# Three rounded passes for two down products of the second feed-forward block

**Profile.** How to read it: one execution, slowest core, us unless ns; L and a number is a source line. 1 busy time by engine, 2 the same in 40 slices (tenths; PEclk the granted TensorE clock), 3 DMA queues, 4 the chain that set the end, 5 groups by cost and what they waited for, 6 DMA issues and landing times.

```text
span 159.0 us, 2899 instructions; the slowest of 8 cores (155.7 to 159.0 us)
## 1 busy us (share of the span) xinstructions
PE 150.2 (94%) x1049; PEld 120.5 (76%) x1049; DVE 106.5 (67%) x286; ACT 87.2 (55%) x158; POOL 32.5 (20%) x34
## 2 busy tenths in 40 slices
PE   7859999999999989999999999999999999899993
PEld 6844356677877978989866887888889977578992
DVE  1339565886669967747978699897538946755641
ACT  3005443359997966379684293946287512262630
POOL 2600314120129991000010100000000001115910
PEclk9995999999999999999999999999999999999999
DMA  4889999999999600057992029999999763000000
GB/s 97 201 297 292 266 220 351 314 304 335 312 292 289 267 10 0 4 150 262 272 325 86 0 66 332 293 232 323 329 362 391 246 167 106 6 0 0 0 0 33
DMA packets 9715, 31.13 MB, mean 196 GB/s; under 512 B 1499, under 2 KB 3558, under 8 KB 8166
## 3 DMA queue, kind: packets, MB, share of 16 engines
q1 hardware_dynamic: 9558, 30.96, 62.2%
q10 hardware_dynamic: 144, 0.00, 0.0%
HBM read 30.82 MB, written 0.13 MB: 195 GB/s over the span
## 4 chain that ended last, share of the span: by engine, by line
PE 69%; DVE 10%; DMA 10%; ACT 4%; issue 3%; SPq 2%; POOL 0%; DVEq 0%; ACTq 0%
PE ps L697 19%; PE ps L728 14%; DMA cn<-ctx_n 10%; PE ps L568 6%; PE ps L707 4%; PE ps L617 3%; PE ps L834 3%; PE ps L722 2%; PE ps L817 2%; PE ps L790 2%; PE ps L580 2%; PE ps L552 2%; PE ps L844 1%; PE ps L545 1%; DVE low_ring L1341 1%
## 5 line engine op out<-in xcount | busy, mean ns | idle before, releaser
L942 ACT ACTIVATE high_ring<-up_ring 128x1024 fp32r<-128x1024 f32 (+3 forms) x30 | 27.8, 976 | 7.2 <-DMA up_ring<-w_in 7.2
L728 PE MATMUL ps<-down_ring,ht 128*128 128x256 f32 (+2 forms) x116 | 27.8, 380 | 0.0
L1341 DVE TENSOR_TENSOR low_ring<-up_ring,high_ring 128x1024 fp32r<-128x1024 f32 (+2 forms) x24 | 26.2, 1129 | 0.0
L697 PE MATMUL ps<-high_ring,xt_h 128*128 128x512 f32 (+3 forms) x60 | 23.8, 399 | 0.0
L501 POOL TENSOR_TENSOR rstd<-var_eps,mhalf 128x1 f32<-128x1 f32 x8 | 4.7, 591 | 91.0 <-DVE var_eps L1194 80.7
L728 PEld LDWEIGHTS ps<-down_ring,ht 128*128 128x128 f32 (+2 forms) x116 | 20.7, 190 | 2.4 <-issue 0.3
L697 PE MATMUL ps<-low_ring,xt_h 128*128 128x512 f32 (+3 forms) x60 | 22.2, 372 | 0.0
L1039 ACT ACTIVATE s_act<-ps,rstd 128x512 f32<-128x512 f32 (+5 forms) x18 | 10.8, 602 | 13.0 <-PE ps L697 10.0
L697 PE MATMUL ps<-high_ring,xt_l 128*128 128x512 f32 (+3 forms) x60 | 17.4, 372 | 0.0
L519 POOL TENSOR_TENSOR low_ring<-up_ring,high_ring 128x1024 fp32r<-128x1024 f32 (+1 forms) x6 | 12.6, 2144 | 3.7 <-issue 3.7
L617 PE MATMUL ps<-kv_w,ct 128*128 128x512 f32 (+1 forms) x32 | 13.1, 546 | 0.0
(11 more groups left out here) (224 smaller groups left out, 250.6 us busy)
## 6 DMA issues: line engine op xcount, KB each, us to landing
up_ring<-w_in SPq DMA_DIRECT2D x11, 1024.0 KB, 9.6
down_ring<-w_in SPq DMA_DIRECT2D x12, 512.0 KB, 11.1
down_ring<-w_in SPq DMA_DIRECT2D x4, 384.0 KB, 10.6
up_ring<-w_in SPq DMA_DIRECT2D x2, 768.0 KB, 13.3
ct<-ctx_t SPq DMA_DIRECT2D x2, 512.0 KB, 8.0
cn<-ctx_n SPq DMA_DIRECT2D x1, 1024.0 KB, 15.3
up_ring<-w_in SPq DMA_DIRECT2D x2, 512.0 KB, 16.2
rest_w<-rest_in SPq DMA_DIRECT2D x1, 1024.0 KB, 18.5
```

What stands on the lines that cost most here:

```text
L697: last = pe.matmul(dst, src[:, k, :], half(g, a, a + group.width), start=p == 0, stop=p == len(parts) - 1)
L728: last = pe.matmul(ps[:, Y_BANK, 0:D], ht[0:size, g % 2, a:a + P], down_ring[0:size, slot, c * D:(c + 1) * D], start=first and c == 0, sto ...
L942: return act.activation(dst, src, ACT.Copy)
L1341: last = dve.tensor_tensor(low_halves(g, a, b), weights(g, a, b), highs(g, a, b).bitcast(F32), ALU.subtract)
```

**Timings so far.**

| what | before |
|---|---|
| median of 3 runs | 161.01 us |
| profiled execution, its own time | 160.82 us |
| its span on the slowest core | 159.0 us (cores: 155.7 to 159.0) |
| PE busy | 150.2 us, 94% of the span |
| DVE busy | 106.5 us, 67% |
| ACT busy | 87.2 us, 55% |
| POOL busy | 32.5 us, 20% |
| down products in f32, L728 on PE | 27.8 us in 116 instructions |
| low halves of up weights, L1341 on DVE | 26.2 us in 24 instructions |
| mean granted clock of TensorE, by core | 0.988 to 1.0 |

**Task.**

```python
def _moe_forward(hidden_states, gate_w, w1, w3, w2, sw1, sw3, sw2):
    x = hidden_states.reshape(-1, H)                 # tokens x 256
    scores = softmax(x @ gate_w.T)
    topk_w, topk_idx = top_k(scores, 2)
    topk_w = topk_w / sum(topk_w)
    h = einsum('th,ehi->eti', x, w1)
    g = einsum('th,ehi->eti', x, w3)
    y_all = einsum('eti,eih->eth', silu(h) * g, w2)  # the down products
    y = sum of y_all over the chosen experts, times topk_w
    shared = silu(x @ sw1) * (x @ sw3) @ sw2
    return y + shared
...
x = x + _L1_xattn_ref(_layernorm(x), ...)
x = x + _L1_ffn_ref(_layernorm(x), ...)              # here
x = x + _L2_xattn_ref(_layernorm(x), ...)
```

**Modification.** The second and third group of the second block (5 and 6, both 512 wide, 4 chunks of 128) join the groups whose down products go in three passes: the 4 f32 matmuls of each become 12 fp32r matmuls, with the hidden columns rounded into `ht_h` and their lows in `ht_l`. ScalarE makes both groups' high halves of the weights in step 0 of the block, GpSimd the lows right after the block's root. In the fourth block nothing changes but the numbering of the slots. What follows from membership in `SPLIT_DOWN` without a line of its own in the diff: VectorE runs `low_hidden(5)` between the hidden columns of group 6 and `low_up(9)`, and `low_hidden(6)` between those of group 7 and `low_up(10)`.

```diff
-SPLIT_DOWN = [g for n in (3,) for g in range(BASE[n], BASE[n + 1] - 1)]
+SPLIT_DOWN = [BASE[1] + 1, BASE[1] + 2] + list(range(BASE[3], BASE[4] - 1))
 DOWN_HIGHS = 3
...
-            for block in (3, 4, 5, 6):
+            def low_down(g):
+                n = GROUPS[g].down_cols
+                pool.wait_ge(down_hi, split_downs(g))
+                pool.tensor_tensor(down_low[:, g % DOWN_SLOTS, 0:n], down_ring[:, g % DOWN_SLOTS, 0:n],
+                                   down_high[:, split_downs(g) % DOWN_HIGHS, 0:n].bitcast(F32), ALU.subtract).then_inc(down_lo, 1)
+
+            power(3)
+            for g in SPLIT_DOWN[:2]:
+                low_down(g)
+            for block in (4, 5, 6):
                 power(block)
...
             pool.wait_ge(gate_ready, len(FFN))
-            for g in SPLIT_DOWN:
...
+            for g in SPLIT_DOWN[2:]:
+                low_down(g)
...
                     if n == 0 and i == 2:
                         centre(slice(CENTRED_FIRST, B))
+                    if n == 1 and i == 0:
+                        for g in SPLIT_DOWN[:2]:
+                            high_down(g)
...
-            for g in SPLIT_DOWN[:2]:
+            for g in SPLIT_DOWN[2:4]:
                 high_down(g)
```

**Effect.** Slower: a run takes 0.62% more time than it did.

| what | before | after |
|---|---|---|
| median of 22 runs each, taken together | 160.83 us | 162.3 us |
| ratio of after to before | | 1.0062 (95% interval 1.0034 to 1.0090) |
| spans of the eight cores, profiled execution | 155.7 to 159.0 us | 156.7 to 158.9 us |
| PE busy | 150.2 us | 148.4 us |
| DVE busy | 106.5 us | 110.3 us |

The kernel became slower, by 0.62%, which is 1.0 us of 160.8. The medians contain some disturbed runs; the ratio leaves these out and is the number to go by.

A forecast was written before the change was run, and what follows sets the result against it. TensorE is busy through the second feed-forward block, but VectorE limits its end just as much. 161.0 + 1.25 = 162.3 us, with TensorE's 0.48 lost in waiting, rounded down to 162.2 for slack; range 161.2 to 163.2.

The forecast's parts named there:

- TensorE's gain: Second feed-forward block: down products of two 512-wide groups take 1.49 us each instead of 1.73, giving back 0.48 us, lost in waiting.
- VectorE's cost: End of the second feed-forward block: two `ht_l` subtractions ahead of the last group's hidden columns make these ready 1.25 us later.
- GpSimd's subtractions priced at nothing: Second feed-forward block: GpSimd's two subtractions are done some 2 us before the down products want them, so cost nothing.
- ScalarE's copies at no price: Step 0 of the second feed-forward block: two copies of the weights' highs fall into ScalarE's idle 2 us, costing nothing.
- The fourth block unchanged: Fourth block: claimed to stay as it was.

**Why the prediction was right.**

The kernel was forecast to be slower by some 1.25 us, at 162.2 us. It came out slower by 0.62% (interval 0.34 to 0.90%), 1.0 us of 160.83, which is 161.8 us. That the median of all runs, 162.3 us, lies only 0.1 us from the forecast is luck. The main cause is the one named: VectorE does its work in program order, and the change puts two subtractions `ht_l`, 0.68 us each and 0.60 from start to start, ahead of the hidden columns of the block's last group. TensorE must turn (transpose) these before it does the down products of the last two groups. The second feed-forward block, from its first up matmul to the norm behind it, got about 1.16 us longer on every core, 17.60 to 18.76 us. With the two subtractions alone, and the down products left in f32, it took 18.75 us and the kernel's ratio was 1.0048 (1.0008 to 1.0089). With everything of the change but these two subtractions (the third pass read the high halves again) it took 17.56 us, ratio 0.9959 (0.9913 to 1.0005).

**TensorE's gain.** Forecast: 0.24 us for each of two groups. Measured: 1.49 us instead of 1.73 us for the first, and passes at the same distances for the second. None of it reached the end: the last turn waits 1.27 us for VectorE. It had been said that TensorE would be early and wait. Even with the two subtractions left out only 0.04 us of the 0.48 came through, since VectorE's chain had just 0.16 us of room before the change (last hidden columns ready at 79.29 us, turned at 79.45).

**VectorE's cost.** Forecast: 1.25 us at the last hidden columns, and the whole of it at the end. Measured from the block's first up matmul: these columns started at 15.49 us before and at 16.69 after, 1.20 us later, twice the 0.60 from start to start where 0.62 had been put. Of that the turn got 1.10, because before the change TensorE came to it a little after the data was there, and after the change it is waiting; the down products and the norm behind them took 0.06 us more. The sum is 1.16 us, so the term was 0.09 too large.

**The step that failed: GpSimd's subtractions priced at nothing.** They were judged by when their results are wanted, some 2 us after their end, and by that they are indeed early: they end at 71.22 us and the down products start at 73.51. What was not asked is what they do to VectorE meanwhile. Its subtraction of the same kind, 0.65 us per piece before, took 2.90 us while GpSimd's ran. With the halves of the weights made alone, and nothing else changed, VectorE's pair grew from 1.29 to 3.49 us and the block by 0.13 us, to 17.73 us. The rest was taken up by gaps: VectorE still waited 1.40 us behind the pair, and TensorE had 1.00 us of room before it turned the hidden columns made next. In the change itself the contention reaches the end of the block not at all: without the two `ht_l` subtractions the last hidden columns start at 15.49 us, as before, and TensorE's small delay disappears in its wait. That the price of nothing came out near is luck, as the forecast had not asked whether a gap stands behind. What it can cost was seen when half of an up subtraction, 1.18 us, was moved into that gap: it took 2.50 us there, delayed the next hidden columns by 0.91 us, and the block lost only 0.23 of its 1.16 extra us.

**ScalarE's copies at no price.** Right: both are done in 2.00 us, and its next activation still waits 0.28 us for TensorE behind them.

**The fourth block unchanged.** Right: from its first turn of hidden columns to its last down products it took 8.21 us before and 8.22 after.

The Trainium skill bears on the failed step, in "SBUF — State Buffer", section "Who interferes with whom": "A DVE instruction with two SBUF inputs contends with a GpSimd instruction that reads SBUF". The trace agrees: the up subtraction, with both inputs in SBUF, went from 0.65 to 2.90 us. The products `hid`, with one 128x176 input in PSUM and one in SBUF, took 0.99 us for three while GpSimd subtracted, and 1.00 us before the change. `ht_l` reads PSUM and SBUF too: it took 0.68 us in the fourth block beside a GpSimd subtraction, and 0.68 us in the second block, where GpSimd had finished.

**What to carry to other kernels.**

When an engine's passes are made cheaper with helpers on another engine, follow the helper's program order to the end of the stage: the last item of a pipeline has nothing behind it to hide a wait, and there 0.16 us of slack was all that two groups' savings could have used. A helper put on GpSimd has to be priced twice, once by when its result is wanted and once by what VectorE does with two SBUF operands at the same time. A gap on VectorE's row is free only for work that GpSimd's does not hold up; here that was work with one of its two large operands in PSUM.

**What the runs showed of the hardware that was not expected.**

- A VectorE subtraction of 128x512 with both inputs in SBUF took 2.90 us beside a GpSimd subtraction, and 0.65 us alone. It ended 0.55 us after GpSimd's first one, near its own length alone, so it had hardly moved while that one ran. It finished while GpSimd's second one was under way. The moved one of 128x1024 started during GpSimd's second subtraction and ended 1.08 us after it; alone such a piece takes 1.18.
- GpSimd lost time too. Its two subtractions of 128x1024 took 2.55 and 2.84 us here, 5.35 us together. In the fourth block of the kernel before, where VectorE meanwhile ran only instructions that read PSUM, two of this size took 2.40 and 2.41 us; the third there has 768 columns:

```profile
L536 POOL TENSOR_TENSOR down_low<-down_ring,down_high x3: 1839/2396/2406, 145.1 to 149.9; 128x1024 fp32r<-128x1024 f32 x2, 128x768 fp32r<-128x768 f32 x1
```

The row gives the shortest, median and longest duration in ns. That the second lost more (0.44 us) than the first (0.15 us) fits with VectorE's 0.55 us at its start; that VectorE's part is what it waited for is not shown by a run.
